# A graph layer on one core: VectorE reads the third layer's weights where TensorE left them, and GpSimd's gathers have one wait a group

### What does this kernel compute?

```python
rbf = cut * sin(freqs * d) / (freqs * d)                  # 8 per edge
h = silu(rbf @ fc_w1 / sqrt(8)); h = silu(h @ fc_w2 / sqrt(64))
w00, w01, w10, w11 = split(h @ fc_w3 / sqrt(64), 4)       # third layer: 4 x 32 weights per edge
gs, gv = l1_s[edge_src], l1_v[edge_src]                   # gathered rows, 32 and 32 x 3
o00 = w00 * gs * sh0
o01 = w01[:, :, None] * gs[:, :, None] * sh1[:, None, :]
o10 = w10[:, :, None] * gv * sh0[:, :, None]
o11 = w11 * einsum('ecm,em->ec', gv, sh1) / sqrt(3)
agg = segment_sum(concat(o00, o11, o01, o10), edge_dst) / cnt
out = x + sc(node_input) + tanh(agg_s @ alpha_w * a) * (agg @ lin2)
```

### Which lines change?

ScalarE's copy of the third layer's result is gone, and with it the buffer `w_sb`; VectorE reads `ps_w` itself, and TensorE writes the next result into it when VectorE has read the last one. GpSimd waits, ahead of a group's gathers, for VectorE's message of the group that used the slot last, where it waited for TensorE's near layer of that group; two further waits within a group, ahead of its third and its fifth gather, are gone.

```diff
-            def w_part(u, i):
-                return w_sb[:, u % 2, :].rearrange("p (t w c) -> p t w c", t=TILES, c=MUL)[:, :, i, :]
+            def w_part(i):
+                return ps_w[:, 0:TILES * P].rearrange("p (t w c) -> p t w c", t=TILES, c=MUL)[:, :, i, :]
...
-                                pool.wait_ge(near_ready, s.i * SLOTS + u - SLOTS + 1)
+                                pool.wait_ge(msg_ready, s.i * SLOTS + u - SLOTS + 1)
                                 pool.nop(nofuse=True)
...
-                            for k, t in enumerate(tiles):
-                                if not first and k == 2:
-                                    pool.wait_ge(h2_done, s.i * SLOTS + u)
-                                    pool.nop(nofuse=True)
-                                if not first and k == 4:
-                                    pool.wait_ge(sums_ready, s.i * SLOTS + u - SLOTS + 1)
-                                    pool.nop(nofuse=True)
+                            for t in tiles:
...
-                            at_least(pe, w_copied, i * SLOTS + u)
+                            at_least(pe, w_read, i * SLOTS + u)
...
-                        def copy_w(i, u):
-                            i, u = i + u // SLOTS, u % SLOTS
-                            n = i * SLOTS + u
-                            act.wait_ge(w_ready, n + 1)
-                            at_least(act, w_read, n - 1)
-                            act.activation(w_sb[:, u % 2, :], ps_w[:, 0:TILES * P], ACT.Copy).then_inc(w_copied, 1)
...
-                        for b in range(GB):
-                            act.wait_ge(key_out[b], 16)
-                        copy_w(0, 0)
...
-                                copy_w(i, u + 1)
...
-                            dve.wait_ge(w_copied, n + 1)
+                            dve.wait_ge(w_ready, n + 1)
...
-                            dve.tensor_tensor(o00[:, h], scaled[:, h, 0:MUL], w_part(u, 0)[:, h], ALU.mult)
+                            dve.tensor_tensor(o00[:, h], scaled[:, h, 0:MUL], w_part(0)[:, h], ALU.mult)
```

More of the change, by code:

```diff
@@ L644, in gnn_kernel @@
             key_all = s2("key_all", [P, 2, GROUP])
-            w_sb = key_all
             assert GB == 3
@@ L724, in gnn_kernel @@
             h1_done, h1_ready, h2_done, h2_ready = sem("h1_done"), sem("h1_ready"), sem("h2_done"), sem("h2_ready")
-            w_ready, w_copied, w_read = sem("w_ready"), sem("w_copied"), sem("w_read")
+            w_ready, w_read = sem("w_ready"), sem("w_read")
             msg_ready, sums_ready = sem("msg_ready"), sem("sums_ready")
@@ L1415, in late @@
                                 dve.wait_ge(msg_ready, n)
-                            dve.wait_ge(w_copied, n + 1)
+                            dve.wait_ge(w_ready, n + 1)
                             dve.wait_ge(lin_sh0_ready, n + 1)
                             at_least(dve, near_ready, n - 1)
-                            dve.tensor_tensor(o10[:, h], scaled[:, h, MUL:].rearrange("p t (m c) -> p t m c", m=3), spread_m(w_part(u, 2))[:, h],
+                            dve.tensor_tensor(o10[:, h], scaled[:, h, MUL:].rearrange("p t (m c) -> p t m c", m=3), spread_m(w_part(2))[:, h],
                                               ALU.mult)
-                            dve.tensor_tensor(o00[:, h], scaled[:, h, 0:MUL], w_part(u, 0)[:, h], ALU.mult)
-                            dve.tensor_tensor(w_s[:, h], w_part(u, 1)[:, h], lin_s(s, u)[:, h], ALU.mult).then_inc(w_s_ready, 1)
+                            dve.tensor_tensor(o00[:, h], scaled[:, h, 0:MUL], w_part(0)[:, h], ALU.mult)
+                            dve.tensor_tensor(w_s[:, h], w_part(1)[:, h], lin_s(s, u)[:, h], ALU.mult).then_inc(w_s_ready, 1)
                             dve.wait_ge(dot_ready, n + 1)
-                            dve.scalar_tensor_tensor(out=o11[:, h], in0=dot[:, u % 2, h], scalar=float(3 ** -0.5), in1=w_part(u, 3)[:, h],
+                            dve.scalar_tensor_tensor(out=o11[:, h], in0=dot[:, u % 2, h], scalar=float(3 ** -0.5), in1=w_part(3)[:, h],
                                                      op0=ALU.mult, op1=ALU.mult).then_inc(w_read, 1)
```

### Where does the old version spend its time?

One profiled execution on the slowest core, in us unless ns is written; L12 is line 12 of the kernel. 1 busy time (PEld: TensorE's weight loads), 2 busy tenths in 40 slices (PEclk: granted clock), 3 DMA queues, 4 the chain that ended last, 5 costly groups with the idle time before them and its releaser, 6 DMA issues. The chain is left out here.

```text
span 2128.6 us, 33065 instructions
## 1 busy us (share of the span) xinstructions
PE 1704.4 (80%) x7969; PEld 1138.9 (54%) x7969; DVE 1778.1 (84%) x4668; ACT 1232.7 (58%) x3310; POOL 1579.5 (74%) x1624
## 2 busy tenths in 40 slices
PE   6588888888888888777787787778878878877886
PEld 6355555555555555544455455455555555555554
DVE  8778888888888888878878888888888888888887
ACT  6556566666665665555555455556556556555653
POOL 7667777777777777777777777777777777777773
PEclk9789888888888888888888888889999989999999
DMA  7423332333233323222222222222332332333332
GB/s 221 105 67 67 77 78 70 72 78 77 66 77 78 77 65 78 63 58 54 57 58 55 56 57 57 58 63 64 78 78 64 78 75 64 78 79 75 67 79 57
DMA packets 347683, 155.59 MB, mean 73 GB/s; under 512 B 237983, under 2 KB 322048, under 8 KB 347584
## 3 DMA queue, kind: packets, MB, share of 16 engines
q0 software_dynamic: 50016, 102.51, 18.2%
q1 hardware_dynamic: 296938, 51.75, 13.6%
q10 hardware_dynamic: 630, 0.29, 0.0%
HBM read 134.27 MB, written 20.15 MB: 73 GB/s over the span
## 5 line engine op out<-in xcount | busy, mean ns | idle before, releaser
L974 POOL DMA_INDIRECT lin_g<-lin_table,src_ix x1563 | 1531.0, 980 | 504.9 <-issue 427.6
L1161 ACT ACTIVATE lin_sh<-lin_g,harm 128x128 f32<-128x128 f32 x1563 | 483.1, 389 | 181.4 <-DMA lin_g<-lin_table,src_ix 181.3
L1034 PE MATMUL ps_near<-msg,onehot 128*64 128x257 f32 x3126 | 473.2, 445 | 0.0
L1022 PE MATMUL ps_w<-w,h 128*128 128x256 f32 x1566 | 441.3, 425 | 0.0
L1022 PEld LDWEIGHTS ps_w<-w,h 128*128 128x128 f32 x1566 | 389.0, 267 | 89.9 <-issue 28.4
L1044 PE MATMUL ps_sums<-near_sums,far_hot 128*128 128x257 f32 x520 | 190.6, 452 | 281.5 <-DVE agg L1478 281.1
L1171 ACT ACTIVATE key_all<-ps_w 128x768 f32<-128x768 f32 x261 | 211.5, 810 | 265.3 <-PE ps_w L1022 265.3
L1003 PE MATMUL ps_h<-rbf,w 32*128 32x192 f32 x1044 | 267.4, 380 | 109.8 <-DVE rbf L1371 109.3
L1034 PEld LDWEIGHTS ps_near<-msg,onehot 128*64 128x64 f32 x3126 | 228.9, 155 | 208.0 <-issue 147.6
L1387 DVE TENSOR_TENSOR lin_sh<-lin_g,ps_meta 128x576 f32<-128x576 f32 (+1 forms) x261 | 196.6, 753 | 135.0 <-DMA lin_g<-lin_table,src_ix 130.2
L1003 PEld LDWEIGHTS ps_h<-rbf,w 32*128 32x128 f32 x1044 | 181.8, 205 | 197.2 <-issue 155.5
(11 more groups left out here) (174 smaller groups left out, 1637.6 us busy)
## 6 DMA issues: line engine op xcount, KB each, us to landing
lin_g<-lin_table,src_ix POOLq DMA_INDIRECT x1563
dist_in<-in_edge_weight SPq DMA_DIRECT2D x67, 96.0 KB
lin_table<-lin_out SPq DMA_DIRECT2D x24, 256.0 KB, 2.4
x_in<-in_x SPq DMA_DIRECT2D x24, 256.0 KB
skip_table<-x_in SPq DMA_DIRECT2D x24, 256.0 KB
xq<-in_x SPq DMA_DIRECT2D x23, 256.0 KB, 3.4
harm<-in_edge_attr SPq DMA_DIRECT2D x66, 48.0 KB
x_in<-skip_table SPq DMA_DIRECT2D x8, 256.0 KB
```

The source lines that it names most:

```text
L974: pool.indirect_dma_start(slot_tiles(s, u)[rows, t, :], None, lin_table, bass.IndirectOffsetOnAxis(ap=src_ix[rows, s.phase, u, col:col + 1 ...
L1022: mm = pe.matmul(ps_w[:, 2 * j * P:(2 * j + 2) * P], cols[:, j, :], w3[:], start=True, stop=True)
L1034: mm = pe.matmul(ps_near[half * NEAR:(half + 1) * NEAR, 0:MSG + 1], onehot[:, u, t, :], msg[:, u % 2, t, :], start=(j == 0), stop=(j == PA ...
L1161: last = act.activation(lin_sh0[:, u % 2, j, :], slot_tiles(s, u)[:, j, :], ACT.Copy, scale=harm[:, s.phase, u, harm_col(j):harm_col(j) + 1])
```

### What were the times without the change?

| | before |
|---|---|
| time, median of 3 | 2126.44 us |
| profiled execution, its own time | 2130.39 us |
| span of its trace | 2128.6 us |
| TensorE busy | 1704.4 us (80%) |
| VectorE busy | 1778.1 us (84%) |
| ScalarE busy | 1232.7 us (58%) |
| GpSimd busy | 1579.5 us (74%) |
| granted TensorE clock, mean | 0.871 |

### Did it help?

New time over old: 0.9667, so faster.

The changed kernel took 2055.44 us, the median of 8 runs (2053.57 to 2057.21), beside 2125.95 us (2123.82 to 2129.01) of the kernel before on the same chip: a ratio of 0.9667, 95% interval 0.9656 to 0.9677, or 70.5 us less. The profiled execution has a span of 2053.6 us, 75.0 us less than the one before.

What follows compares the result with a forecast made beforehand. GpSimd's gathers were taken to bound the kernel: 1954 us at 1.25 us each plus 70.5 and 31 us gives 2055 us, or 2111 us if long records stay. Between them it forecast 2080 us, range 2050 to 2118 us, 8 in 10.

Steps and rivals of the forecast that it cites:

- GpSimd's gathers bound the kernel.: Steady part: GpSimd's 1563 gathers set the time, 1.298 us each, 7.8 us a group of six.
- With every gather at 1.25 us the time is 2055 us.: GpSimd's gathers unhindered: a stretch of 1954 us, with 70.5 us ahead and 31 us behind, 2055 us.
- the sum with the long records kept: GpSimd's gathers: if longer records stay, mean 980 ns against median 944, 56 us in all, the time is 2111 us.
- The long records.: GpSimd's gathers: some records are longer, 56 us in all; whether they stay was left open, the middle taken.
- VectorE's work stays the same in PSUM.: VectorE's product takes 746 ns with one operand in PSUM, 751 ns with both in SBUF, so its work is unchanged.
- VectorE without its two waits needs 190 us less, so it does not bind.: VectorE's waits, 130.2 us for gathered rows and 59.6 us for the weights' copy: without them it does not bind first.
- The copy that is gone.: ScalarE's copy of the third layer's weights, 211.5 us, disappears; no gain of its own was summed.
- TensorE's next third layer now waits for VectorE.: Added wait until VectorE has read the last layer: about 4 us of VectorE work against 2.7 us of matmuls; little shows.
- the way to 2150 us: Rival: one weights buffer puts TensorE and VectorE in lockstep, 261 groups lose 0.2 us each; slower by over 0.2% had 0.10.
- The first wait now asks only for the message.: GpSimd's first wait in a group needs only VectorE's message, which precedes TensorE's near layer; no separate size given.

### Why was the prediction right?

The main cause of the gain: GpSimd's 1563 indirect gathers set the kernel's pace, and the change brought their distance from 1.298 us down to 1.250 us, the distance of two that nothing hinders. 1562 steps of 0.048 us are 75 us, and the kernel became 70.5 us faster (2125.95 to 2055.44 us), its span 75.0 us shorter. It took both halves of the change. The one that weighs more, 53 of the 75 us, is that VectorE's four products with the third layer's weights no longer have both operands in SBUF: with such an operand put back, and nothing else (a tile that never receives the weights, so the messages lack them), the gathers' mean record went from 945 back to 979 ns and the kernel to 2104.97 us. The rest is GpSimd's waits for TensorE: its idle time fell by 21 us, and with the waits changed alone and the copy kept the kernel took 2107.04 us. They would have cost more if they had stayed, since with the operand in PSUM and the old waits GpSimd's idle time rose by 40 us over that of the kernel before, and the kernel took 2115.92 us.

The steps of the prediction, one by one:

- *GpSimd's gathers bound the kernel.* Right. In every kernel that was run the time follows the distance of the gathers: 1.250 us at 2055 and 2057 us, 1.256 at 2071, 1.267 at 2083, 1.284 and 1.285 at 2105 and 2107, 1.288 at 2116, 1.298 at 2126. (At 2071 us, with the copy made but not read, part of the loss lies behind the last gather.)
- *With every gather at 1.25 us the time is 2055 us.* The distance was right: 1563 gathers were forecast to take 1954 us and took 1952.7. That the sum meets the time to the microsecond (2055.44 us) is luck: it leaves out the 1.8 us by which the time exceeds the span, and the first gather came 2.2 us earlier and the end 1.6 us later after the last gather than it had them. The forecast of 2080 us stood 25 us above, because it took the middle between that floor and 2111 us, the sum with the long records kept. The range, 2050 to 2118 us, held both sums, so that the time fell into it says little of why.
- *The long records.* This is the step that was left open and mis-sized: the prediction did not say what makes a gather's record 980 ns in the mean where the median is 944, and took the middle between their staying and their going. They went: 13 records above 1.0 us are left of 234. Their cause was in the diff: the four products' operand moves from SBUF to PSUM. What the prediction named, the waits and the copy, gives little without it: with only the waits changed the kernel took 2107.04 us, and with the copy gone as well but the operand still in SBUF 2104.97 us, both near the upper sum of 2111 us.
- *VectorE's work stays the same in PSUM.* Right for VectorE (745 ns beside 751 ns), and incomplete: the price of the operand's place was paid by GpSimd.
- *VectorE without its two waits needs 190 us less, so it does not bind.* It does not bind, but the waits did not go: for gathered rows 72.3 us are left of 130.2, and for the weights 57.5 of 59.6.
- *The copy that is gone.* It was given no part in the sum. Put back but not read it cost 16 us of span (about 22 us by the ratios), by its latency ahead of the message; the rest of its 211 us was off the path.
- *TensorE's next third layer now waits for VectorE.* It does, 50.4 us in 73 times, and the weights' wait of VectorE is 57.5 us where it was 59.6. Nothing of that reaches the end while GpSimd sets the pace, so the way to 2150 us did not open.
- *The first wait now asks only for the message.* Right, and worth 27 us once the rest is changed: with that wait on the near layer again the kernel took 2082.66 us. In the kernel before it came late for 0.4 us in all.

The Trainium skill, in its page "SBUF — State Buffer", section "SBUF: two separate sides", says that a VectorE operation with two SBUF inputs and a GpSimd operation that reads SBUF exclude each other, the later one being blocked until the first has finished. The traces agree in part. Of the 234 long gathers of the kernel before, which read their row numbers from the tile `src_ix`, 229 lie beside VectorE's operations with two SBUF operands, and 158 end with the last of the four products. They differ in the order: in the kernel with the operand in SBUF, a gather that began 0.34 us after the start of the first product ended only with the fourth, 0.30 us late, though the other three products had begun after it, and they ran their usual 0.35 us. Nor is every overlap paid for: none of the 196 gathers that would have ended in the first 0.95 us of the four products was above 1.0 us. At which moment of its run a gather can be held, and why 50 of them end 0.28 to 0.83 us after the products, was not separated; nor was which of the four products it takes.

### What carries over to other kernels?

When GpSimd's instructions set the pace, read the distance of their starts and compare the mean record with the median. If some records are longer, look at what ends together with them: here it was a product on VectorE with both operands in SBUF, and one operand in PSUM cost VectorE nothing (745 ns beside 751) and gave GpSimd 35 ns a gather in the mean.

A wait on the pacing engine should ask for the earliest event that makes it safe. Two that were always met cost nothing here (1.250 us from gather to gather with and without them); one that comes late can swallow what another repair gives: the waits alone gave 19 us, the operand alone 10, both 70. So two repairs of the same engine are to be tried together before either is judged small.

### What was not expected of the hardware?

An indirect gather that GpSimd issues was lengthened from 0.94 to as much as 1.55 us by VectorE's operations with two SBUF operands: 234 of 1563 gathers were above 1.0 us, about one in seven, and 13 after the change. ScalarE's copy of 128x768 from PSUM to SBUF, 0.81 us a group, did nothing to them (945 ns with it and without, VectorE reading PSUM). And the stretching sat on the same gathers of a group, the fourth and the fifth (208 of the 234), probably since VectorE waits for GpSimd's rows and the two keep their phase: in the kernel before, the distance after these was 1.39 and 1.34 us in the mean, after the others 1.25 to 1.30 us.
